# A DLRM forward pass: everything from the pairwise dots on runs per 128 samples, and the first top layer turns its operands round

## What was changed

From the dots on, the steps run per half-tile of 128 samples, in a new list `half_tile`. The order of gathers and turns is kept, but the turns of the next half-tile now stand between the products of one half-tile. The first top layer has the 128 samples stationary and 512 weight columns moving, in two steps instead of four; ScalarE takes the relu of the first 512 outputs and VectorE that of the other 512, and a new step "zt" transposes the result, eight 128x128 blocks a half-tile, for the second top layer. The transposes of "pairs" keep their count of 13 but are done for each half-tile with 64 columns stationary; those of "flat" move 64 columns. The row indices are loaded in another layout: the first half-tile's in four small DMAs from two queues, all others in eight DMAs behind the fourth weight load.

```diff
+def half_tile(h, behind=True, turns=True, splits=()):
+    o = 1 - h
+    unit = [[("turn", NU * o + u)] if turns else [] for u in range(NU)]
+    rest = [parts(o, j, j + 1) if behind else [] for j in range(4, 7)]
+    split = [[("split", n)] for n in splits] + [[]] * 8
+    dot = [[("dot", DOTS * h + i, i % 2)] for i in range(DOTS)]
+    return (dot[0] + split[0] + [("x", h)] + dot[1] + split[1] + unit[0] + dot[2] + split[2] + dot[3] + split[3]
+            + rest[0] + [("pairs", 2 * h, 0), ("pairs", 2 * h + 1, 1)] + split[4]
+            + rest[1] + unit[1] + [("flat", h, 0)] + split[5]
+            + rest[2] + unit[2] + [("top0", 2 * h, 1)] + split[6] + unit[3] + [("top0", 2 * h + 1, 1)] + split[7]
+            + ([("x in vecs", h)] if turns else [])
+            + [("zt", 2 * h, 0)] + unit[4] + ([("top1", o, 2)] if behind else []) + [("zt", 2 * h + 1, 0)]
+            + parts(h, 0, 2) + unit[5] + parts(h, 2, 3) + unit[6] + parts(h, 3, 4))
+
+BODY = half_tile(0) + half_tile(1)
+FIRST = half_tile(0, behind=False, splits=range(9, 17)) + half_tile(1)
+LAST = half_tile(0) + half_tile(1, turns=False) + parts(1, 4, 7) + [("top1", 1, 2)]
...
@@ ScalarE
                 elif kind == "top0":
-                    last = nc.scalar.activation(z0_use(n, 0), src[:, :, 0:TILE], ACT.Relu)
+                    last = nc.scalar.activation(z[:, 0:TOP // 2], src[:, 0, :], ACT.Relu)
+                elif kind == "zt":
+                    last = nc.scalar.activation(z0_use(n % 2, 0), src[:, n % 2, :], ACT.Copy)
...
@@ VectorE
                 elif kind == "top0":
-                    last = relu_low(z0_use(n, 1), src[:, :, 0:TILE], z0_use(n, 0))
+                    last = nc.vector.tensor_scalar(z[:, TOP // 2:], src[:, 1, :], 0.0, 0.0, ALU.max, ALU.max)
+                elif kind == "zt":
+                    last = nc.vector.tensor_tensor(z0_use(n % 2, 1), src[:, n % 2, :],
+                                                   z0_use(n % 2, 0).bitcast(F32), ALU.subtract)
...
@@ TensorE
-                    for k, a in enumerate((range(8), range(8, 13))[n]):
+                    for k, a in enumerate((range(8), range(8, 13))[n % 2]):
                         last = nc.tensor.transpose(
-                            dst[:, k // 4, k % 4 * P:k % 4 * P + P],
+                            dst[0:2 * GROUPS, k // 4, k % 4 * P:k % 4 * P + P],
                             dots[:, 2 * a:2 * a + 2, :].rearrange("p e g -> p (e g)"), ident[:, :])
...
-                            last = nc.tensor.transpose(dst[:, b, q * P:q * P + P],
-                                                       pairs[:, q, at:at + P], ident[:, :])
+                            last = nc.tensor.transpose(dst[:, b, q * 2 * GROUPS:(q + 1) * 2 * GROUPS],
+                                                       pairs[:, q, at:at + P], ident[0:2 * GROUPS, 0:2 * GROUPS])
                 elif kind == "top0":
-                    for c in range(2):
-                        last = split_product(
-                            dst[:, c, 0:TILE], [parts_of(w_top0, k, chunk(2 * n + c)) for k in range(4)],
-                            [(x[:, 0, :], x[:, 1, :])] + [(flat_a[:, 0, e, :], flat_a[:, 1, e, :]) for e in range(2)]
-                            + [(flat_b[:, 0, :], flat_b[:, 1, :])])
+                    outputs = slice(n % 2 * (TOP // 2), (n % 2 + 1) * (TOP // 2))
+                    last = split_product(
+                        dst[:, n % 2, :], [(x[:, 0, :], x[:, 1, :])]
+                        + [(flat_a[:, 0, e, :], flat_a[:, 1, e, :]) for e in range(2)]
+                        + [(flat_b[:, 0, :], flat_b[:, 1, :])],
+                        [parts_of(w_top0, k, outputs) for k in range(4)])
+                elif kind == "zt":
+                    for k in range(4):
+                        at = (n % 2 * 4 + k) * P
+                        last = nc.tensor.transpose(dst[:, n % 2, k * P:k * P + P], z[:, at:at + P], ident[:, :])
```

More of the change, by code:

```diff
@@ L35 @@
 HALVES = TILE // P
-GROUPS = TILE // 4
+HALF = TILE // HALVES
+GROUPS = HALF // 4
 PITCH = 32
@@ L68, with parts @@
 OTHERS = ("turn", "split", "zeros", "x in vecs", "x", "part", "half")
-def parts(n, first, end):
-    return [("part", n, j) for j in range(first, end)]
+def parts(h, first, end):
+    return [("part", h, j) for j in range(first, end)]
 def bottom(r):
@@ L79, in bottom @@
     if r == ROUNDS - 1:
-        return [("bottom1", r, r % 3), ("turn", 2 * r), ("turn", 2 * r + 1), ("bottom2", r, r % 3)]
+        return [("bottom1", r, r % 3), ("turn", 2 * r), ("bottom2", r, r % 3)]
     return [layer0[0], ("bottom1", r, r % 3), layer0[1], ("turn", 2 * r), ("split", 5 + r), ("half", r + 1),
@@ L88 @@
      ("split", 3), ("zeros",), ("split", 4)]
[L89 to L110, removed]
+    + bottom(0) + bottom(1) + [("x in vecs", 1)] + bottom(2) + bottom(3) + [("split", 8)])
+def half_tile(h, behind=True, turns=True, splits=()):
[11 more added lines that the diff above has]
+            + parts(h, 0, 2) + unit[5] + parts(h, 2, 3) + unit[6] + parts(h, 3, 4))
@@ L115, in uses, with of_act, of_dve @@
     return [s for s in steps if s[0] not in OTHERS]
-def top1_pair(n, steps, done):
-    return next(s[2] for s in uses(steps)[done:] + uses(BODY) if s[:2] == ("top1", n))
 def uses_named(steps):
     return [s[:2] for s in uses(steps)]
+def of_act(step):
+    return step[0] != "top1" and not (step[0] == "top0" and step[1] % 2)
+def of_dve(step):
+    return step[0] != "bottom2" and not (step[0] == "top0" and step[1] % 2 == 0)
 def by_act(steps):
-    return sum(s[0] != "top1" for s in uses(steps))
+    return sum(of_act(s) for s in uses(steps))
 def by_dve(steps):
-    return sum(s[0] != "bottom2" for s in uses(steps))
+    return sum(of_dve(s) for s in uses(steps))
 def first_banks(steps):
@@ L171, in sem @@
             return ctx.enter_context(nc.semaphore(name))
[L175 to L178, removed]
+        staged = sb("staged", [P, SLOTS, STAGED], F32)
+        z = sb("z", [P, TOP], F32)
+        z0 = sb("z0", [P, 2, MT, HALF], F32R)
         w_top1_at = (nc.sbuf_base + 31) // 32 * 32
@@ L206, in dlrm @@
         x_all = sb("x_all", [P, BATCH], F32)
[L207 to L210, removed]
+        x = sb("x", [P, 2, HALF], F32R)
+        flat_a = sb("flat_a", [P, 2, 2, HALF], F32R)
+        flat_b = sb("flat_b", [P, 2, HALF], F32R)
+        pairs = sb("pairs", [2 * GROUPS, 4, PAIR_PITCH], F32)
         hidden = sb("hidden", [P, 2, TOP // 2], F32)
@@ L287, in dots_out @@
         def dots_out(n, q):
-            return dots[32 * q:32 * q + (32 if q < 3 else FEATURES), :, 8 * n:8 * n + 8].rearrange("i j g -> i g j")
+            at = n % DOTS * 8
+            return dots[32 * q:32 * q + (32 if q < 3 else FEATURES), :, at:at + 8].rearrange("i j g -> i g j")
         def pairs_in(src, bank, a):
-            block_ = src[:, bank, :].rearrange("p (a q i) -> p a q i", a=4, q=4)
+            block_ = src[0:2 * GROUPS, bank, :].rearrange("p (a q i) -> p a q i", a=4, q=4)
             return block_[:, a % 4, :, 2 * a + 1:FEATURES]
@@ L297, in flat_a_in, with x_in_vecs, z0_use, rows_from @@
         def flat_a_in(src, parity):
-            return src[:, 0, :].rearrange("p (q e g) -> p e q g", q=4, e=2)[:, parity]
+            return src[:, 0, 0:2 * HALF].rearrange("p (q e g) -> p e q g", q=4, e=2)[:, parity]
         def flat_b_in(src, parity):
-            return src[64:128, 1, :].rearrange("p (q e g) -> p e q g", q=4, e=2)[:, parity]
+            return src[64:128, 1, 0:2 * HALF].rearrange("p (q e g) -> p e q g", q=4, e=2)[:, parity]
         def by_q(samples):
             return samples.rearrange("p (q g) -> p q g", q=4)
-        x_in_vecs = vecs[:, :, :, 0].rearrange("p g q -> p q g")
+        def x_in_vecs(h):
+            return vecs[:, GROUPS * h:GROUPS * (h + 1), :, 0].rearrange("p g q -> p q g")
         def x_of(tile):
-            return x_all[:, bass.ds(tile * TILE, TILE)]
-        def z0_use(n, part):
-            return z0[:, part, 2 * n:2 * n + 2, :]
+            return x_all[:, bass.ds(tile * HALF, HALF)]
+        def z0_use(c, part):
+            return z0[:, part, 4 * c:4 * c + 4, :].rearrange("p k n -> p (k n)")
+        def rows_from(q, c, halves):
+            at = 64 * c + 32 * (q // 2)
+            return indices[at:at + 32, 2 * halves.start + q % 2:2 * halves.stop:2, :]
         block = ctx.enter_context(nc.Block())
@@ L319, in _ @@
         def _(sp):
-            for arrived, halves in ((first_idx_in, slice(0, HALVES)), (idx_in, slice(HALVES, TILES * HALVES))):
-                sp.dma_start(rows[:, halves, :], indices[:, halves, :]).then_inc(arrived, 16)
+            for q in (0, 1):
+                sp.dma_start(first_rows[32 * q:32 * q + 32, :], rows_from(q, 0, slice(0, 1))[:, 0, :])\
+                  .then_inc(first_idx_in, 16)
             for n, (kind, k, nrows, ncols) in enumerate(RAW):
@@ L336, in _ @@
                     sp.dma_start(cols[:, :], columns).then_inc(cols_in, 16)
+                if n == 3:
```

(155 more changed lines are left out.)

34 lines of the change are left out of this document (15 added, 19 removed).

## The computation

```python
x = relu(dense_x @ bot_w0.T + bot_b0)          # 13 -> 512
x = relu(x @ bot_w1.T + bot_b1)                # -> 256
x = relu(x @ bot_w2.T + bot_b2)                # -> 128
ly = vmap(lambda W, idx: W[idx])(emb_W, lS_i)  # 26 gathered rows a sample
T = concatenate([x[:, None, :], transpose(ly, (1, 0, 2))], axis=1)   # 27 vectors a sample
Z = einsum('bid,bjd->bij', T, T)
Zflat = Z[:, LI, LJ]                           # the 351 pairs below the diagonal
R = concatenate([x, Zflat], axis=1)            # 479 features
z = relu(R @ top_w0.T + top_b0)                # -> 1024
z = relu(z @ top_w1.T + top_b1)                # -> 1024
p = sigmoid(z @ top_w2.T + top_b2)             # -> 1
```

## Where the time went without the edit

| | |
|---|---|
| time, median of three runs | 590.21 us (589.76 to 590.47) |
| profiled execution, own time | 592.2 us |
| span of its profile | 590.4 us |
| TensorE matmul busy (PE) | 506.4 us, 86% |
| GpSimd busy (POOL) | 403.7 us, 68% |
| VectorE busy (DVE) | 258.0 us, 44% |
| ScalarE busy (ACT) | 202.6 us, 34% |
| mean granted TensorE clock | 0.955 of full speed |
| chain that ended last | POOL 54%, PE 20%, issue 18%, DMA 3%, DVE 2%, ACT 1% |

### Profiler output for the unedited kernel

How to read it: one execution, slowest core, us unless ns; L and a number is a source line. 1 busy time by engine, 2 the same in 40 slices (tenths; PEclk the granted TensorE clock), 3 DMA queues, 4 the chain that set the end, 5 groups by cost and what they waited for, 6 DMA issues and landing times.

```text
span 590.4 us, 8984 instructions
## 1 busy us (share of the span) xinstructions
PE 506.4 (86%) x3280; PEld 450.6 (76%) x3280; DVE 258.0 (44%) x475; ACT 202.6 (34%) x368; POOL 403.7 (68%) x423
## 2 busy tenths in 40 slices
PE   1997585998799987897889878997789889998997
PEld 0786575997789776886789677986688678977885
DVE  3985645253344344334254343534425244434313
ACT  3463655231425043232424143323323142503200
POOL 6777777777777777777777777777777777770000
PEclk9997866899899999999899999999999999998999
DMA  7754643333333333333333333333333333330000
GB/s 184 228 123 86 191 86 50 54 51 54 52 54 54 53 55 49 53 53 54 51 52 53 52 52 53 51 52 54 52 55 49 53 52 51 53 53 11 2 0 2
DMA packets 16640, 36.71 MB, mean 62 GB/s; under 512 B 7504, under 2 KB 7760, under 8 KB 16624
## 3 DMA queue, kind: packets, MB, share of 16 engines
q0 software_dynamic: 13312, 27.29, 29.6%
q1 hardware_dynamic: 3312, 9.20, 5.2%
HBM read 36.46 MB, written 0.01 MB: 62 GB/s over the span
## 4 chain that ended last, share of the span: by engine, by line
POOL 54%; PE 20%; issue 18%; DMA 3%; DVE 2%; ACT 1%; POOLq 1%; SPq 1%; DVEq 0%
POOL ring L359 54%; PE banks L630 14%; PE banks L688 3%; DMA ring<-tables,row_now 2%; PE turned L641 1%; DMA staged<-dense 1%; PE banks L678 1%; PE banks L694 0%; POOLq L381 0%; DVE w_top L475 0%; ACT w_top L399 0%; SPq L328 0%; ACT dots L427 0%; ACT h L417 0%; POOLq L386 0%
## 5 line engine op out<-in xcount | busy, mean ns | idle before, releaser
L359 POOL DMA_INDIRECT ring<-tables,row_now x416 | 402.5, 968 | 128.0 <-issue 125.0
L630 PE MATMUL banks<-w_top,z 128*128 128x512 f32 x768 | 194.9, 405 | 0.0
L630 PEld LDWEIGHTS banks<-w_top,z 128*128 128x128 f32 x768 | 143.2, 192 | 28.0
L688 PE MATMUL banks<-vecs 128*123 128x104 f32 x1024 | 120.8, 278 | 2.9 <-ACT vecs L408 1.5
L688 PEld LDWEIGHTS banks<-vecs 128*123 128x123 f32 x1024 | 119.5, 196 | 5.0 <-ACT x_all L423 2.2
L641 PE MATMUL turned<-ident,ring 128*128 128x128 f32 x416 | 67.9, 286 | 53.9 <-DMA ring<-tables,row_now 50.2
L404 ACT ACTIVATE vecs<-turned 128x512 f32<-128x512 f32 (+1 forms) x56 | 56.7, 1013 | 137.5 <-PE turned L641 137.1
L641 PEld LDWEIGHTS turned<-ident,ring 128*128 128x128 f32 x416 | 50.2, 147 | 67.6 <-issue 48.2
L427 ACT ACTIVATE dots<-banks 32x208 f32<-32x208 f32 x128 | 67.0, 523 | 73.9 <-PE banks L688 73.0
L564 DVE COPY dots<-banks 32x208 f32<-32x208 f32 (+1 forms) x128 | 66.8, 522 | 40.3 <-PE banks L688 39.0
L525 DVE COPY vecs<-turned 128x512 f32<-128x512 f32 (+1 forms) x56 | 55.9, 998 | 48.3 <-PE turned L641 47.7
(11 more groups left out here) (52 smaller groups left out, 218.7 us busy)
## 6 DMA issues: line engine op xcount, KB each, us to landing
ring<-tables,row_now POOLq DMA_INDIRECT x416, 3.4
staged<-top_w SPq DMA_DIRECT2D x12, 512.0 KB, 4.0
staged<-dense SPq DMA_DIRECT2D x6, 128.0 KB, 5.4
staged<-bot_w SPq DMA_DIRECT2D x1, 512.0 KB, 6.1
b_rows<-top_b SPq DMA_DIRECT2D x1, 512.0 KB, 5.5
w_rows<-top_w SPq DMA_DIRECT2D x1, 512.0 KB, 6.4
staged<-bot_w SPq DMA_DIRECT2D x3, 64.0 KB, 2.2
rows<-indices SPq DMA_DIRECT2D x1, 182.0 KB, 2.5
```

The costliest lines, as they stand in the source:

```text
L359: nc.gpsimd.indirect_dma_start(out=ring[:, f, :], out_offset=None, in_=table_rows, in_offset=bass.IndirectOffsetOnAxis(ap=row_now[h][:, f: ...
L630: ins = nc.tensor.matmul(dst, w, v, start=first and k == 0, stop=last and k == len(terms) - 1)
L688: last = nc.tensor.matmul(dst[0:DOT_ROWS, g // 4, g % 4 * P:g % 4 * P + 4 * TABLES], group.rearrange("p q f -> p (q f)")[:, 0:DOT_ROWS], g ...
```

## A guess before measuring

GpSimd's gathers were taken to set the pace until the last one, the work behind it the end. Terms of -1 - 6.1 - 11.0 + 2.0 = -16 us, with 1.5 us allowed for lag, gave 575.5 us, range 572 to 584.

## Timing with the edit

The edit saved 2.6% of the run time.

The changed kernel takes 574.67 us (574.19 to 575.46) against 590.15 us (589.76 to 590.47) of the kernel before: a ratio of 0.9739, with a 95% interval of 0.9722 to 0.9756, or 15.5 us less.

The account below looks back on a forecast made before the run.

Parts of the forecast that it names:

- gathers set the pace until the last one: GpSimd's 416 gathers, 1.27 us apart from 3.4 to 531.6 us, set the pace, with TensorE behind them.
- the loop costs TensorE more: In the loop, a tile gains 16 + 13 transposes, 3.3 us, and about 1 us more of waits.
- The slack: TensorE's waits for gathered rows in the loop, 7.4 us a tile, under which the added work fits with a thin margin.
- The terms of the sum for the work behind the last gather: Changes expected behind the last gather: -1 - 6.1 - 11.0 + 2.0 = -16 us.
- First layer: First top layer behind the last gather: 24 products, 5.5 us, per 128 samples, against 11.6 us for 256; -6.1 us.
- second: Second top layer behind the last gather: 48 products, 11.0 us, per 128 samples, against 22.0 us for 256; -11.0 us.
- transposes with their copies: Eight new transposes behind the last gather, 1.0 us, and 1 us allowed for their copies; +2.0 us.
- from the dots to the first layer: Dots, pairs, flat and their copies stay behind the last gather, with half-size flat copies about 1 us shorter.
- The allowance of 1.5 us for a late turn or lag at the end: 1.5 us allowed for some lag at the end or a late turn in the first tile.

## Afterwards

### Why the prediction was right

The forecast was 575.5 us, and the kernel took 574.67.

- **Main cause: half as much work lies behind the last gather.** Before and after, 416 gathers run 1.27 us apart until about 531 us, whatever TensorE does meanwhile. Behind them the changed kernel runs the two top layers for 128 samples instead of 256: the first layer takes 5.55 instead of 11.58 us, the second 11.17 instead of 21.95. Shown by an experiment: with the loop untouched, but the top layers of one more half-tile put behind the last gather again, the kernel took 587.23 us, 12.6 more than the change as made and 0.3% less than the kernel before (interval 0.07 to 0.53%), where the change takes 2.6% less. Some 2 of these 12.6 us are the lower clock after TensorE's idling in that run; the rest is the work put back.
- **That gathers set the pace until the last one was right.** With 14 of 26 gathers a half-tile, the kernel before took 521.74 instead of 588.82 us, a tile 55.8 instead of 65.0 us.
- **That the loop costs TensorE more, 4.3 us a tile (3.3 for 29 more transposes, 1 of waits), and that this hides under its slack, was right, the cost a little too low.** With 14 gathers, so that TensorE sets the pace, a tile took 55.8 us in the old form and 60.9 in the new one: 5.1 us more, of which 0.9 are recorded waits (1.1 against 0.2 us) and the rest is TensorE's busy time. With all gathers a tile takes 65.0 us in both, so none of it shows. Under the slack of 9.2 us the change gains 15.5 us; without the pace of the gathers the new form is the slower one, 557.03 us against 521.74.
- **The slack was read too small.** The forecast took the waits for gathered rows, 7.4 us a tile, as TensorE's slack; it was 9.2. A wait costs more than its length here, in two ways. Products overlap, and a wait ends that: in the tile from 349.63 to 414.59 us of the kernel before, at full clock throughout, six waits add up to 8.0 us, and TensorE was busy for 56.74 us, against 55.55 in a tile with 14 gathers, 1.2 us more for the same work. And the clock falls behind some waits: in the tile before that one, four turns behind a wait of 2.72 us and the six products after them took 1.09 and 2.55 us, where 0.60 and 1.64 are usual, at a granted clock of 0.58 (289.2 to 292.6 us):

```profile
289.30 1.09 PE L641 MATMUL turned<-ident,ring 128*128 128x128 f32 x4 [2.72 <-DMA ring<-tables,row_now]
290.04 2.55 PE L630 MATMUL banks<-w_top,z 128*128 128x512 f32 x6
...
354.33 0.63 PE L641 MATMUL turned<-ident,ring 128*128 128x128 f32 x4 [2.64 <-DMA ring<-tables,row_now]
354.72 1.64 PE L630 MATMUL banks<-w_top,z 128*128 128x512 f32 x6
```

  The last two rows show a wait of 2.64 us that left no such trace. The mean granted clock between 131 and 520 us was 0.98 in the kernel before and 1.00 in the changed one; with 14 gathers, in the kernel before, it was 1.00 too (131 to 460 us). The Trainium skill, "TensorE: Matmul & The Clock Gate", section "What's actually happening", has half rate as the default state, which activity lifts; the first two rows agree, the last two show that not every such wait brings it on. For the forecast the slack read too small meant a margin on the safe side.
- **The terms of the sum for the work behind the last gather held.** First layer -6.1 us forecast, -6.0 measured; second -11.0 and -10.8; transposes with their copies +2.0 and +2.2; from the dots to the first layer -1 and -1.5. Not forecast: -1.2 us between the last turn and the first dot, where the six products ran at a granted clock of 0.57 before (2.81 us) and of 1.00 after (1.65 us).
- **That the forecast missed by only 0.8 us is in part luck.** Between the two profiled executions the end moved by 17.7 us, three more than the forecast's 14.7, the sum of 16 less an allowance for lag. The rows that the sum was read from belong to an execution of the kernel before that was 2.0 us slower than its median, which made up for two of those three us.
- **The allowance of 1.5 us for a late turn or lag at the end was not needed.** The first tile does put TensorE behind: in the changed kernel the second "pairs" (the first transposes of the dots, one group a half-tile) stand at 99.09 us, where the later pace, counted back, has them at 89.9 (284.90 less six times 32.5). But half-tiles then run at some 30.5 us against 32.5 of the gathers until the lag is gone at about 250 us:

```profile
99.09 1.58 PE L713 MATMUL banks<-ident,dots 128*64 128x128 f32 x13
...
220.96 1.58 PE L713 MATMUL banks<-ident,dots 128*64 128x128 f32 x13
...
480.07 1.58 PE L713 MATMUL banks<-ident,dots 128*64 128x128 f32 x13
...
512.57 1.58 PE L713 MATMUL banks<-ident,dots 128*64 128x128 f32 x13
```

  These are the "pairs" of half-tiles in the changed kernel: four half-tiles between the first two rows, 30.5 us each; one between the last two, 32.5 us. On a batch of a few tiles the lag would, by these rows, stand at the end; no run shows that.
- **The turned first layer is what lets half-tiles pay.** On half-tiles with the weights stationary in the first layer and 128 samples moving, as the form before had it, the kernel took 647.25 us: a product of 128 columns took 0.113 us against 0.120 for 256 and 0.229 for 512, so that halving the samples hardly shortened that layer, TensorE needed 34.7 us a half-tile and became the limit. The Trainium skill, "TensorE: Matmul & The Clock Gate", section "Back-to-back issue gap", says that in a stream of weight loads and products both set the spacing; it gives 81 ns at 128 columns and 131 ns at 512, and these products of float32 split in halves, each with its weight load, took 113 and 229 at full clock, so here the measurement decides.

What stays open: how the rest of the gain, the 4 to 5 us that the work put back by the experiment doesn't cover, divides. Candidates are the shorter copies behind "flat", the second transposes, the clock behind the last gather, and the products of the second top layer behind the last turn, of which the experiment put 24 back and left 24 out (126 before, 102 in the experiment, 78 after). The kernel before scatters by several us between executions (585.41 to 591.99), more than that rest.

### What to carry to other kernels

When one engine feeds the others at a fixed pace, find its last item in the trace and list what runs behind it: a smaller last piece shortens that list, even where it makes every piece dearer, as long as the dearer pieces fit under the pace. Measure the slack by making the pacing engine do less, as the waits alone understated it here. Before cutting the moving side of a product, see what a shorter product costs; where it costs the same, turn the operands so that the long side moves.

### What the runs showed of the hardware

With the first layer in products of 128 columns, TensorE was busy for 10.0 of 10 us between 80 and 90 us, and its granted clock was 0.50 (1.2 GHz) from the first of these products, at 73.65 us behind a pause of 2.65 us, to the last, at 95 us. It was back at 1.00 from 104 us on, behind 5.3 us of products of 512 columns. In the changed kernel, whose products of 512 columns start at 73.75 us behind a pause of 2.52 us, it was 1.00 from 78 us on. Between 300 and 307 us the clock of the run with 128 columns was at 0.50 again: it had fallen at about 299 us, in another stretch of such products that started at 296.03 us behind a wait of 0.70 us, a wait that other half-tiles have as well (at 157.31 and 226.68 us) and that left the clock at 1.00 there. By the Trainium skill, "TensorE: Matmul & The Clock Gate", section "What's actually happening", a busy engine runs at 2.4 GHz; this run shows an engine with a full busy share at 1.2 GHz.
